# Every second head's softmax weights moved as bytes and widened on GpSimd

## The edit

For odd heads ScalarE writes the 1,024 integers as bytes into half a slot, key j beside key j + 512, and the transpose moves 512 two-byte elements a row, half as many as before, into a staging slot in `HT`. GpSimd then copies the bytes to 16-bit integers in `pbT`, three heads behind the biases and in the same instruction stream as these. Even heads stay as they were. ScalarE still waits for the landing of the transpose four heads before; for odd heads TensorE waits for GpSimd's copy.

```diff
+        pbT16 = part(8192, 4096, I16).rearrange("p (s h c n) -> p s h c n", s=8, h=2, c=4)
+        staged = HT[:, :, :].rearrange("p k n -> p (k n)")[:, 0:1024].bitcast(I16).rearrange("p (s c n) -> p s c n", s=4, c=4)
...
+        def packed(h):
+            return h % 2 == 1
...
         def turned_probs(eng, t, h):
-            eng.wait_ge(pt_landed[h % 8], t * 32 + (16 * (h // 8) + 16))
+            if packed(h):
+                eng.wait_ge(unpacked, t * (H // 2) + (h // 2 + 1))
+            else:
+                landed_probs(eng, t, h)
...
+                    if packed(h):
+                        if u >= 8:
+                            sp.wait_ge(unpacked, u // 2 - 3)
+                        sp.dma_start_transpose(staged[:, (h % 8) // 2, :, :], e16[:, h % 4, 0:HALF])\
+                          .then_inc(pt_landed[h % 8], 16)
...
                 if h >= 4:
-                    turned_probs(act, t, h - 4)
+                    landed_probs(act, t, h - 4)
...
-                f(e16[:, h % 4, :], psum[:, at:at + 2, :].rearrange("p a n -> p (a n)"), ACT.Exp,
+                if packed(h):
+                    to = e16[:, h % 4, 0:HALF].bitcast(U8).rearrange("p (c two) -> p two c", two=2)
+                    from_ = psum[:, at:at + 2, :]
+                else:
+                    to, from_ = e16[:, h % 4, :], psum[:, at:at + 2, :].rearrange("p a n -> p (a n)")
+                f(to, from_, ACT.Exp,
...
+            def unpack(u):
+                h = u % H
+                pool.wait_ge(pt_landed[h % 8], (u // H) * 32 + (16 * (h // 8) + 16))
+                if u >= 8:
+                    pool.wait_ge(xv_done, u - 7)
+                nc.gpsimd.tensor_copy(pbT16[:, h % 8, :, :, :], staged[:, (h % 8) // 2, :, :].rearrange("p c n -> p (c n)")
+                                      .bitcast(U8).rearrange("p (c n two) -> p two c n", c=4, two=2)).then_inc(unpacked, 1)
+
             for t in range(B):
                 for h in range(H):
                     bias(t, h)
+                    if t * H + h >= 3 and packed(h - 3):
+                        unpack(t * H + h - 3)
+            unpack(B * H - 3)
+            unpack(B * H - 1)
```

More of the change, by code:

```diff
@@ L23 @@
 U32 = mybir.dt.uint32
+U8 = mybir.dt.uint8
 P = 128
@@ L331, in build @@
         l_done, nb_ready, x_done, xv_done = sem("l_done"), sem("nb_ready"), sem("x_done"), sem("xv_done")
+        unpacked = sem("unpacked")
         pt_landed = [sem(f"pt_landed{n}") for n in range(8)]
@@ L380, in bc, with landed_probs @@
             return bass.AP(ap.tensor, ap.offset, dims)
+        def packed(h):
+            return h % 2 == 1
+        def landed_probs(eng, t, h):
+            eng.wait_ge(pt_landed[h % 8], t * 32 + (16 * (h // 8) + 16))
         def turned_probs(eng, t, h):
-            eng.wait_ge(pt_landed[h % 8], t * 32 + (16 * (h // 8) + 16))
+            if packed(h):
+                eng.wait_ge(unpacked, t * (H // 2) + (h // 2 + 1))
+            else:
+                landed_probs(eng, t, h)
         def logit_bank(t, h):
@@ L438, in turn @@
                     sp.wait_ge(x_done, u + 1)
[L439 to L442, removed]
+                    if packed(h):
[5 more added lines that the diff above has]
+                        if u >= 8:
+                            sp.wait_ge(xv_done, u - 7)
+                        sp.dma_start_transpose(pbT[:, h % 8, :, :], e16[:, h % 4, :].bitcast(F16))\
+                          .then_inc(pt_landed[h % 8], 16)
                 for t in range(B):
@@ L1233, in soft @@
                 if h >= 4:
-                    turned_probs(act, t, h - 4)
+                    landed_probs(act, t, h - 4)
                 elif not (isinstance(t, int) and t == 0):
-                    turned_probs(act, t - 1, h - 4 + H)
+                    landed_probs(act, t - 1, h - 4 + H)
                 at = logit_bank(n, h)
-                f(e16[:, h % 4, :], psum[:, at:at + 2, :].rearrange("p a n -> p (a n)"), ACT.Exp,
+                if packed(h):
+                    to = e16[:, h % 4, 0:HALF].bitcast(U8).rearrange("p (c two) -> p two c", two=2)
+                    from_ = psum[:, at:at + 2, :]
+                else:
+                    to, from_ = e16[:, h % 4, :], psum[:, at:at + 2, :].rearrange("p a n -> p (a n)")
+                f(to, from_, ACT.Exp,
                   bias=nbias[:, h % 4:h % 4 + 1], scale=qs[:, u:u + 1] if isinstance(u, int) else qs[:, bass.ds(u, 1)],
```

## The computation

```python
def _fq_unsigned(x, axis):
    s = jnp.max(x, axis=axis, keepdims=True) / 255.0
    s = jnp.maximum(s, 1e-08)
    q = jnp.clip(jnp.round(x / s), 0.0, 255.0) * s
...
attn = jnp.einsum('bhqd,bhkd->bhqk', q, k)
attn = jax.nn.softmax(attn.astype(jnp.float32), axis=-1)
attn = _fq_unsigned(attn, axis=-1)
out = jnp.einsum('bhqk,bhkd->bhqd', attn, v)
```

## Where the time went without the edit

| what | value |
|---|---|
| time, median of 3 runs | 784.12 us (783.77 to 785.77) |
| the profiled execution, own time | 786.19 us |
| the profiled execution, span | 784.4 us |
| first to last start of the 128 exponentials (L1238) | 431.9 to 615.1 us |
| 500 to 520 us: busy DVE, ACT, POOL; granted TensorE clock; DMA share | 15.12, 15.88, 3.44 us; 0.91; 0.97 |
| 560 to 580 us: the same | 17.95, 18.80, 3.71 us; 1.00; 0.86 |
| transposes (L441): median from issue to landing | 2.8 us |

### Its profile

The page is one execution under the profiler, slowest core; times in us unless marked ns, Lnnn a source line. Parts: engine busy times, 40 slices in busy tenths (PEclk is TensorE's granted clock), DMA queues, the critical chain, the costliest instruction groups (busy, mean ns, idle before and its releaser), DMA issues.

```text
span 784.4 us, 14325 instructions
## 1 busy us (share of the span) xinstructions
PE 643.9 (82%) x4574; PEld 479.0 (61%) x4584; DVE 512.2 (65%) x1095; ACT 367.8 (47%) x735; POOL 204.8 (26%) x302
## 2 busy tenths in 40 slices
PE   2998689999868998999166888888888779899990
PEld 1434456667657888899155455556555568778880
DVE  5898566666655955774483887879988667422223
ACT  1222133333434113676236888889999531233330
POOL 2770002124201561322220111112111407223230
PEclk9999889999957999999688998999999769999996
DMA  8992791000100273886500889988889607488855
GB/s 288 316 309 91 213 148 32 1 0 1 41 0 1 89 227 93 243 244 184 168 1 0 160 185 175 164 168 195 193 191 188 126 1 225 123 241 256 254 186 181
DMA packets 230888, 115.67 MB, mean 147 GB/s; under 512 B 147820, under 2 KB 226348, under 8 KB 230828
## 3 DMA queue, kind: packets, MB, share of 16 engines
q1 hardware_dynamic: 225692, 103.55, 53.8%
q0 software_dynamic: 4032, 11.05, 3.9%
q10 hardware_dynamic: 1104, 0.34, 0.2%
HBM read 62.38 MB, written 31.15 MB: 119 GB/s over the span
## 4 chain that ended last, share of the span: by engine, by line
PE 39%; issue 21%; DMA 12%; DVE 11%; ACT 7%; POOL 7%; SPq 3%; ACTq 0%; POOLq 0%; DVEq 0%
PE psum L836 8%; DMA CT<-rows_by_slot 5%; PE psum L756 4%; POOL nbias L1935 3%; PE psum L847 3%; DMA area<-CT 3%; ACT CT L1238 3%; POOL rows_by_slot L1907 3%; PE psum L594 2%; PE psum L630 2%; PE psum L595 2%; PE psum L681 2%; PE psum L597 2%; PE psum L651 2%; PE psum L790 1%
## 5 line engine op out<-in xcount | busy, mean ns | idle before, releaser
L1749 DVE TENSOR_REDUCE peaks<-psum 128x1 f32<-128x1024 f32 x128 | 154.2, 1221 | 36.3 <-PE psum L919 31.2
L1238 ACT ACTIVATE CT<-psum,nbias,qs 128x1024 int16<-128x1024 f32 x128 | 153.4, 1202 | 19.0 <-DMA area<-CT 9.2
L919 PE MATMUL psum<-keys,area 96*128 96x512 bf16 x256 | 81.7, 402 | 26.4 <-ACT CT L1238 23.3
L836 PE MATMUL psum<-HT,area 128*88 128x128 f32 x832 | 99.3, 273 | 0.0
L836 PEld LDWEIGHTS psum<-HT,area 128*88 128x88 f32 x832 | 93.4, 157 | 0.2
L1914 POOL DMA_INDIRECT outs_by_pick<-area,dsti x52 | 50.6, 973 | 137.4 <-DVE dsti L1624 86.7
L554 PE MATMUL psum<-causal,identb 128*128 128x256 bf16 x422 | 74.4, 291 | 8.8 <-DMA area<-CT 6.0
L1935 POOL TENSOR_SCALAR nbias<-peaks,qs 128x1 f32<-128x1 f32 x128 | 33.9, 265 | 177.8 <-DVE peaks L1749 169.7
L1632 DVE TENSOR_TENSOR HT<-psum,HT 88x256 f32<-88x256 f32 x52 | 21.9, 420 | 88.3 <-ACT HT L1157 88.3
L554 PEld LDWEIGHTS psum<-causal,identb 128*128 128x128 bf16 x422 | 42.5, 104 | 48.4 <-DMA area<-CT 10.5
L847 PE MATMUL psum<-area,HT 88*128 88x256 f32 x208 | 53.7, 380 | 1.1 <-ACT area L1163 1.1
(11 more groups left out here) (250 smaller groups left out, 1299.1 us busy)
## 6 DMA issues: line engine op xcount, KB each, us to landing
area<-gate_up_by_row SPq DMA_DIRECT2D x52, 352.0 KB
area<-down_by_row SPq DMA_DIRECT2D x52, 176.0 KB
CT<-rows_by_slot SPq DMA_DIRECT2D x52, 129.0 KB, 4.2
gate_up_by_row<-in_moe SPq DMA_DIRECT2D x4, 1280.0 KB, 12.7
area<-outs_by_pick SPq DMA_DIRECT2D x16, 256.0 KB, 5.3
rows_by_slot<-CT SPq DMA_DIRECT2D x1, 3712.0 KB, 26.5
wm<-in_moe SPq DMA_DIRECT2D x9, 384.0 KB, 4.2
rows_by_slot<-CT SPq DMA_DIRECT2D x1, 2944.0 KB, 12.3
```

The lines of the kernel that those rows point to most:

```text
L836: last = mm(bank(5 + b % 2)[0:FH, at:at + P], wgu[b % 5][:, g * 2 + k, c * FH:(c + 1) * FH], xTb[b % 3][:, k, :], start=(k == 0), stop=(k ...
L919: last = mm(bank(logit_bank(n, h) + c), QS[:, u, :] if isinstance(u, int) else QS[:, bass.ds(u, 1), :].rearrange("p a c -> p (a c)"), KS[: ...
L1238: f(e16[:, h % 4, :], psum[:, at:at + 2, :].rearrange("p a n -> p (a n)"), ACT.Exp, bias=nbias[:, h % 4:h % 4 + 1], scale=qs[:, u:u + 1] i ...
L1749: red(peaks[:, h % 4:h % 4 + 1], psum[:, at:at + 2, :].rearrange("p a n -> p (a n)"), AX.X, ALU.max, negate=True).then_inc(peak_found, 1)
```

## On the chip

Slower: a run takes 0.74% more time than it did.

| | median | lowest to highest | ratio to the kernel before, 95% interval |
|---|---|---|---|
| before | 785.75 us | 781.95 to 789.38 us (16 runs) | 1 |
| changed | 792.11 us | 786.73 to 797.98 us (16 runs) | 1.0074 (1.0052 to 1.0096) |

The changed kernel is slower by 0.74%, 5.8 us by the ratio. Its profiled execution took 791.76 us and spans 790.0 us. The 128 exponentials start from 434.5 to 618.3 us, 183.8 us against 183.2 us before. So in these two profiles the stage itself differs by only 0.6 us of 5.6; 2.6 us lie ahead of it, where no instruction was changed, and 2.4 us behind it.

A forecast was written before the change was run, and what follows sets the result against it. It took ScalarE and the DMA engines as nearly full in the cross attention: 784 - 6 (fewer transpose waits) + 2 (delays, last copy) = 780 us, range 772 to 793 us, with chance 0.52 for faster by over 0.3%.

The forecast's parts named there:

- The DMA engines are nearly full, so a quarter less to transpose gives 6 us.: Cross attention: most of ScalarE's 9.2 us waiting for transposes goes, some returns as waits for biases; gain about 6 us.
- The copy takes about 1.3 us.: GpSimd's added copy of 1,024 elements, without a profile row: bounded at 0.93 to 2.1 us, estimated at 1.3 us.
- Logits, maximum, bias and exponentials of a head leave some 0.8 us until its bank pair is used again, so a bias may come 0.3 us late.: Bank pair loop: 3.50 us against 4.32 us for three heads, so every second bias 0.3 us later is borne.
- 2 us are charged for delays that are not absorbed and for the last copy.: GpSimd's copies: 2 us added for unabsorbed delays and the last copy, which stands ahead of the last products.
- The strongest way to slower: a copy of 2.1 us fills GpSimd, 792 us.: GpSimd needs 2.95 us for two heads against 2.88, stage grows about 8 us; slower in all 0.32.

## Review

### Why the prediction was wrong

**The main cause.** A gain of 4 us was forecast, to 780 us. The change made the kernel slower by 0.74% because its copies stand in GpSimd's instruction stream between the biases, and a copy whose transpose has not landed holds back the biases behind it, which ScalarE needs for its next exponentials. In the profile of the stage the copies waited 28 times for a landing, 17.7 us in all, and ScalarE's waits for biases rose from 7.6 to 15.4 us. With every instruction left in its place and the copies reading bytes that had landed before, so that all but the last two no longer waited, the kernel took 780.17 us instead of 792.11: 0.9945 of the time before instead of 1.0074. With the right bytes, and the copies issued one head later, it took 784.57 us, 0.9980, though TensorE then waited more for the turned weights.

**Step by step.**

- *The DMA engines are nearly full, so a quarter less to transpose gives 6 us.* The direction was right, the size was off: with the halved transposes and no copies the kernel took 0.9961 of the time before, 3.1 us. ScalarE's wait for landings fell from 9.2 to 4.6 us there, not to nothing. The change did empty the DMA engines (their share of the stage fell from 0.91 to 0.68), but a transpose hardly became quicker: the median from issue to landing went from 2.8 us for 1,024 elements a row to 2.4 us for 512.
- *The copy takes about 1.3 us.* It took 1.036 us. The Trainium skill's page GPSIMD Engine Reference, section 3.1, gives 1.03 cycles an element for loop bodies of at most two operations, which at the page's 1.2 GHz is an estimate of 879 ns for 1,024 elements. The trace's 1,036 ns lie 157 ns above that.
- *Logits, maximum, bias and exponentials of a head leave some 0.8 us until its bank pair is used again, so a bias may come 0.3 us late.* This held as far as the copies' own time goes. With 64 copies of the same length at the same places, none of which waited for a transpose, the kernel took 0.9991 of the time before, and ScalarE waited 7.8 us for biases against 7.6.
- *2 us are charged for delays that are not absorbed and for the last copy.* Here the prediction failed: in place of the 2 us the runs show some 8.9 us, from 0.9961 of the time before with the halved transposes and no copies to 1.0074 with the copies. It priced the copy as work that starts when its turn comes, and did not ask whether its bytes are there by then. They barely are. The timeline of the changed kernel has SyncE issue a byte transpose and GpSimd run that head's copy in an undisturbed stretch:

```profile
571.66 1.21 SPq L455 DMA_TRANSPOSE HT<-CT  x1
...
573.94 0.27 POOL L1959 TENSOR_SCALAR nbias<-peaks,qs 128x1 f32<-128x1 f32 x1 [1.14 <-DVE peaks L1773]
...
574.26 1.04 POOL L1967 CAST area<-HT 128x1024 int16<-128x1024 uint8 x1
...
575.39 0.27 POOL L1959 TENSOR_SCALAR nbias<-peaks,qs 128x1 f32<-128x1 f32 x1
```

Issue at 571.66 plus the median 2.4 us is 574.06, and the copy starts at 574.26: a margin of 0.2 us. A transpose that lands later than that stops GpSimd, and the longest took 4.2 us. Before, the exponential of a head waited for the transpose of four heads earlier as well, but went on as soon as it had landed. The change puts the copy of those bytes and then the exponential's own bias, 1.04 + 0.27 us, between that landing and that exponential. What the halved transposes gave back was spent there, and more.
- *The strongest way to slower: a copy of 2.1 us fills GpSimd, 792 us.* The time is the one measured, but by luck: the copy took half of that, and GpSimd, far from full, still waited 60.5 us of the stage for maxima.

**What stays open.** With the last two odd heads of the last tile moved as before, so that no copy stood at the end of the stage, the kernel took 1.0049 of the time before; the interval (1.0018 to 1.0080) overlaps the changed kernel's, so a part of the loss may lie behind the last head. It is not the main part: the kernel whose copies read earlier bytes kept that end as it was and took 0.9945.

Why some transposes take 4 us to land was not tried, but the traces show what the late ones have in common. Of the 896 transposes of this stage in the profiles of the seven kernels (before, changed and five experiments) 173 took over 3.0 us to land, and during each of them a packet moved on one of the two DMA queues that the profile calls instruction. Of the 619 during which no such packet moved, none took that long; the other 104 met one and were in time. In the changed kernel 12 of the copies' 28 waits, 12.0 of the 17.7 us, were for a transpose that met such a packet, and so were all 10 waits, 9.2 us, of ScalarE before, which the change set out to shorten. The DMA queues of the changed kernel (packets, MB, share of 16 engines) while a transpose landed late, from 601.98 to 606.27 us:

```profile
q1 hardware_dynamic: 1982, 0.49, 81.4%
q8 instruction: 1, 0.02, 2.4%
```

and while the one of the timeline above landed in time, from 571.66 to 574.26 us:

```profile
q1 hardware_dynamic: 1541, 0.38, 64.7%
```

No run took these packets away or moved them, so that they make the landings late is not shown.

### What to carry to other kernels

Work that is moved to an engine with spare time has two costs: its duration, and the waits that it brings into that engine's instruction order, where everything behind it waits too. Before it goes in front of an instruction that another engine needs at once, compare when its input lands with when its turn comes, for slow transfers as well as the median; a turn later may cost the consumer a short wait and still be worth more (here 0.94% of the time). And where an engine waits for one landing, look at what halving a transfer takes off the time to its landing, not only off its bytes: here 2.8 us became 2.4 us.

### What the runs showed of the hardware

- A DMA transpose of 512 two-byte elements on each of 128 partitions held SyncE's queue for 1.217 us (median), against 1.259 us for one of 1,024, and landed 2.4 against 2.8 us after its issue, although the DMA share of the stage fell from 0.91 to 0.68.
- ScalarE wrote 1,024 bytes a row at a step of two bytes in nearly the time that it takes for 1,024 16-bit integers: 1,206 ns on average against 1,200 ns in the same kernel.
- GpSimd copied 1,024 bytes to 16-bit integers, read at a step of two bytes, in 1,036 to 1,040 ns, and VectorE's maxima, which ran beside it, kept their length (1,220 against 1,221 ns).
- A transpose during which a packet moved on a queue that the profile calls instruction landed late in 173 of 277 cases (over 3.0 us), one without such a packet in none of 619; whether the packet is the cause was not tried.
